# Three of 25 table tiles filled cell by cell with adding transfers from GpSimd

**Profiler page.** The page is one execution under the profiler, slowest core; times in us unless marked ns, Lnnn a source line. Parts: engine busy times, 40 slices in busy tenths (PEclk is TensorE's granted clock), DMA queues, the critical chain, the costliest instruction groups (busy, mean ns, idle before and its releaser), DMA issues. The chain is left out here.

```text
span 4150.6 us, 49764 instructions
## 1 busy us (share of the span) xinstructions
PE 3037.9 (73%) x14357; PEld 2249.9 (54%) x14357; DVE 2544.0 (61%) x4646; ACT 1124.8 (27%) x2266; POOL 1419.2 (34%) x1393
## 2 busy tenths in 40 slices
PE   4335655555556547858898849999979995999598
PEld 2212222222222335637888837777759884888486
DVE  8468888888888553458999851111146666333333
ACT  1111111111111122214555523333325552000122
POOL 4677777777777434437000000000000000011343
PEclk8667777767777868979999959999989998999799
DMA  3467777777777553435344350000014442454433
GB/s 99 145 199 223 225 223 222 225 223 225 223 223 225 168 182 83 67 100 182 157 176 189 148 174 13 6 13 13 6 59 136 142 133 94 164 174 159 116 65 53
DMA packets 259707, 586.67 MB, mean 141 GB/s; under 512 B 45244, under 2 KB 166337, under 8 KB 249633
## 3 DMA queue, kind: packets, MB, share of 16 engines
q0 software_dynamic: 105584, 294.01, 25.8%
q1 hardware_dynamic: 136672, 240.77, 16.4%
q10 hardware_dynamic: 17360, 50.80, 4.0%
HBM read 421.02 MB, written 167.04 MB: 142 GB/s over the span
## 5 line engine op out<-in xcount | busy, mean ns | idle before, releaser
L2097 PE MATMUL gnn_p_msg<-gnn_msg,gnn_ident 128*128 128x512 f32 x928 | 672.9, 892 | 571.8 <-DVE gnn_msg L2185 571.8
L2050 POOL DMA_INDIRECT gnn_got<-kv,gnn_index x928 | 877.0, 945 | 282.6 <-issue 282.6
L2097 PEld LDWEIGHTS gnn_p_msg<-gnn_msg,gnn_ident 128*128 128x128 f32 x928 | 258.2, 292 | 986.1 <-issue 986.1
L2566 PE MATMUL tables_p_pair<-tables_spread,tables_hot 128*128 128x100 f32 x3328 | 396.4, 278 | 19.2 <-DVE tables_spread L2540 18.5
L2566 PEld LDWEIGHTS tables_p_pair<-tables_spread,tables_hot 128*128 128x128 f32 x3328 | 381.8, 193 | 33.3 <-DVE tables_spread L2540 33.2
L2171 DVE TENSOR_TENSOR gnn_prod<-gnn_got,gnn_p_both 128x2048 f32<-128x2048 f32 x116 | 265.4, 2288 | 111.3 <-DMA gnn_got<-kv,gnn_index 111.3
L790 DVE SCALAR_TENSOR_TENSOR ffn_acc<-ffn_pC,ffn_gates,ffn_acc 128x256 f32<-128x256 f32 x200 | 88.9, 480 | 395.5 <-PE ffn_pC L641 395.5
L2827 PE MATMUL gnn_p_sum<-gnn_hs,gnn_edge 128*128 x2500 | 286.3, 277 | 14.3 <-DVE gnn_edge L2856 14.0
L2827 PEld LDWEIGHTS gnn_p_sum<-gnn_hs,gnn_edge 128*128 128x128 f32 x2500 | 283.1, 193 | 18.9 <-issue 18.2
L561 ACT ACTIVATE ffn_h<-ffn_pA,ffn_hb,ffn_hs 128x384 f32<-128x384 f32 (+1 forms) x320 | 197.4, 617 | 352.2 <-PE ffn_pA L611 352.2
L2174 DVE TENSOR_REDUCE gnn_score<-gnn_prod 128x64 f32<-128x2112 f32 x116 | 273.0, 2353 | 8.5
(11 more groups left out here) (423 smaller groups left out, 4750.4 us busy)
## 6 DMA issues: line engine op xcount, KB each, us to landing
weight_table<-tables_weight_slab SPq DMA_DIRECT2D x13, 3200.0 KB, 9.3
count_table<-tables_count_row SPq DMA_DIRECT2D x13, 3200.0 KB, 10.6
slabs<-weight_table SPq DMA_DIRECT2D x25, 1600.0 KB, 7.1
gnn_cell<-count_table ACTq DMA_DIRECT2D x50, 576.0 KB, 3.8
state<-gnn_out SPq DMA_DIRECT2D x116, 136.0 KB
ffn_xs<-by_expert SPq DMA_DIRECT2D x60, 260.0 KB, 3.3
gnn_got<-kv,gnn_index POOLq DMA_INDIRECT x928, 3.7
gnn_cell<-count_table ACTq DMA_DIRECT2D x25, 448.0 KB, 3.4
```

The lines of the kernel that those rows point to most:

```text
L2050: pool.indirect_dma_start(out=got[k][:, r, :], out_offset=None, in_=kv_dram, in_offset=rows_at(index[k][:, r:r + 1])).then_inc(gathered[k] ...
L2097: last = nc.tensor.matmul(p_msg[k][:], ident[:], msg[k][:, r:r + 2].rearrange("p r h d -> p (r h d)"), start=(r == 0), stop=(r == R - 2))
L2566: last = nc.tensor.matmul(at, hot[c % AHEAD][:, r, :], spread[c % AHEAD][:, r, :], start=True, stop=True)
```

**Starting point.**

- median of three runs: 4157.1 us
- the profiled execution, and its span: 4152.18 us, 4150.6 us
- busy over the span: PE, DVE, ACT, POOL: 73%, 61%, 27%, 34%
- tables stage, TensorE's first to last product: 1878.8 to 2379.4 us
- 1940 to 2340 us: PE, DVE, POOL busy: 356.62, 377.53, 29.51 us
- 2420 to 2500 us (front part of ffn1): PE, DVE, POOL busy: 58.27, 47.89, 0.00 us
- 2620 to 3060 us (dense experts): PE, DVE, POOL busy: 411.52, 89.74, 0.10 us

**Task.**

```python
# x: 3125 x 256 nodes; 103125 edges sorted by dst; _layernorm in front of every block
x = x + gnn0(...)                       # attention over the edges
x = x + ffn0(...)                       # 6 experts, two chosen per row
alpha = softmax(leaky_relu(l[row] + r[col], 0.01), axis=1)      # L1_gnn, 4 heads
tmp = einsum('nh,nhd->nd', alpha[:n], xt[col[:n]]); x = x + broadcast(tmp over heads)
x = x + ffn1(...)                       # dense, 8 experts, batch norm folded into scale and bias
num = segment_sum(exp(-lrelu)[:, None] * h[dst], src)           # L2_gnn: per pair (src, dst)
x = x + elu(num / segment_sum(exp(-lrelu), src)); x = x @ W.T + b + x
x = x + relu(segment_sum((x @ W)[src] * edge_weight[:, None], dst) + b)   # L3_gnn
x = x + ffn3(...)                       # 8 experts, two chosen per row
```

**Change tried.**

1. `table_phase` covers 22 tiles, 11 pairs. The cells of tiles 22 to 24 are added to both tables by GpSimd, one transfer of 128 cells for each slot, tile and table: 64 x 3 x 2 = 384. Slots 0 to 21 (132 transfers) are issued in the tables stage behind the neighbours' gathers, slots 22 to 63 (252) in ffn1. Each (table, tile) has a semaphore, and its next transfer is issued once its last has landed.
2. In ffn0 SyncE clears those tiles' part of both tables (2 x 4.9 MB) from a zero tile, behind the stores of x and ahead of the small clears of `by_expert`.
3. `find_slots` works out the 2 x 3 x 64 cell numbers and values (`find_cells`) on VectorE, in group four of the projection xt.
4. ffn1: the fold of the batch norm moves from ahead of the first group to behind the mix of group four, and its square roots to ScalarE's third group. The sum over the four heads becomes two adds in place of one strided reduce.

```diff
@@ moe_phase: GpSimd, ScalarE, VectorE
                 pool.sem_inc(stored, 16)
+                add_more(pool)
...
-                if n_bn:
-                    act.wait_ge(features_loaded, 16 * len(feature_loads))
-                for b in bn:
-                    if b is not None:
-                        act.activation(b[3][:], b[3][:], ACT.Sqrt, bias=epsb[:, 1:2]).then_inc(bn_std, 1)
-                if n_bn:
-                    act.wait_ge(bn_ready, 1)
                 for g in range(GROUPS):
+                    if n_bn and g == GROUPS - 3:
+                        act.wait_ge(features_loaded, 16 * len(feature_loads))
+                        for b in bn:
+                            if b is not None:
+                                act.activation(b[3][:], b[3][:], ACT.Sqrt, bias=epsb[:, 1:2]).then_inc(bn_std, 1)
...
                 act.wait_ge(features_loaded, 16 * len(feature_loads))
+                if n_bn:
+                    act.wait_ge(bn_ready, 1)
                 with act.Fori(0, GROUPS) as g:
...
-                    dve.tensor_reduce(mean[:], mixed[:].rearrange("p t (h d) -> p t d h", h=MIX), AX.X, ALU.add)
+                    dve.tensor_tensor(mixed[:, :, 0:F // 2], mixed[:, :, 0:F // 2], mixed[:, :, F // 2:F], ALU.add)
+                    dve.drain()
+                    dve.tensor_tensor(mean[:], mixed[:, :, 0:F // 4], mixed[:, :, F // 4:F // 2], ALU.add)
...
                 for g in range(GROUPS):
                     mix(g)
+                    if g == GROUPS - 2:
+                        fold_features()
@@ sparse_moe_phase (ffn0): SyncE
+                if clear:
+                    sp.wait_ge(pool_set, 1)
+                    for late_rows in clear[1]:
+                        sp.dma_start(late_rows.rearrange("(p n m) a -> p n (m a)", p=P, m=clear[0].shape[1]),
+                                     clear[0][:].rearrange("p (a m) -> p a m", a=1)
+                                     .to_broadcast([P, LATE * NP // clear[0].shape[1], clear[0].shape[1]]))\
+                            .then_inc(cells_cleared, 16)
                 sp.wait_ge(zero_set, 1)
@@ find_slots and the new transfers
+DENSE = 22
+LATE = TILES - DENSE
+BESIDE_TABLES = 22
...
+            find_cells(dve)
...
+def add_cells(s, tables, cell_at, cell_of, s0, s1):
+
+    added = [[s.sem(f"cells_added{j}_{t}") for t in range(LATE)] for j in range(2)]
+    pool_waited = s.sem("cells_waited")
+
+    def run(pool):
+        for i in range(s0, s1):
+            for j in range(2):
+                for t in range(LATE):
+                    if i > s0:
+                        pool.wait_ge(added[j][t], (i - s0) * 16)
+                        pool.sem_inc(pool_waited, 1)
+                    pool.indirect_dma_start(out=tables[j], in_=cell_of[:, j, t, i:i + 1], in_offset=None,
+                                            out_offset=rows_at(cell_at[:, j, t, i:i + 1]), compute_op=ALU.add)\
+                        .then_inc(added[j][t], 16)
+        for j in range(2):
+            for t in range(LATE):
+                pool.wait_ge(added[j][t], (s1 - s0) * 16)
+                pool.sem_inc(pool_waited, 1)
@@ table_phase
-    PAIRS = TABLE_TILES // 2
+    PAIRS = DENSE // 2
...
+                add_more(pool)
                 pool.wait_ge(neighbours_loaded, 32 * TILES)
```

More of the change, by code:

```diff
@@ L336, in moe_phase @@
 def moe_phase(nc, name, ident_dram, left, right, x_dram, mixed_dram, out_dram, router, gate, w1, hidden_act, w2, w3, b3,
-              inner_norm=None):
+              beside, inner_norm=None):
     Ex, _, H = w1.shape
@@ L444, in moe_phase @@
         HID = Ex * 2 * (MB + 2 * deep)
+        add_more = beside(s)
         banks = [(0, 2), (2, 4), (4, 5)]
@@ L660, in _, with fold_features @@
                 dve.tensor_scalar(before[:], steps[:], 0.0, None, ALU.is_lt)
-                if n_bn:
+                dve.drain()
+                def fold_features():
+                    if not n_bn:
+                        return
                     dve.wait_ge(features_loaded, 16 * len(feature_loads))
@@ L676, in _ @@
                     dve.drain().then_inc(bn_ready, 1)
-                else:
-                    dve.drain()
                 dve.wait_ge(mix_ready, 1)
@@ L807, in sparse_moe_phase @@
 def sparse_moe_phase(nc, name, ident_dram, before_dram, x_dram, out_dram, sorted_dram, router, gate, w1, act_1, b1,
-                     w2, b2, w3, b3, inner_norm=None, slab=None):
+                     w2, b2, w3, b3, inner_norm=None, slab=None, clear=None):
     Ex, _, H = w1.shape
@@ L928, in sparse_moe_phase @@
         base_stored = s.sem("base_stored")
+        cells_cleared = s.sem("cells_cleared")
         all_added = s.sem("all_added")
@@ L1050, in _ @@
                     sp.wait_ge(late_loaded[e], 16)
+                if clear:
+                    sp.wait_ge(cells_cleared, 16 * len(clear[1]))
             @block.gpsimd
@@ L1055, in _ @@
                 pool.memset(ones[:], 1.0)
+                if clear:
+                    pool.memset(clear[0][:], 0.0)
                 pool.iota(steps[:], [[-1, Ex], [1, Ex]], base=0, channel_multiplier=0)
@@ L1489, in _, with ffn0 @@
                 share_out(block_total(dve))
-def ffn0(nc, a, x, out, by_expert):
+def ffn0(nc, a, x, out, by_expert, clear):
     p = "L0_ffn_"
@@ L1496, in ffn0, with ffn1 @@
                      "softmax_top2_softmax", a[p + "expert_w1"], ACT.Relu, a[p + "expert_b1"],
-                     a[p + "expert_w2"], a[p + "expert_b2"], a[p + "expert_w3"], a[p + "expert_b3"])
-def ffn1(nc, a, left, right, x, mixed, out):
+                     a[p + "expert_w2"], a[p + "expert_b2"], a[p + "expert_w3"], a[p + "expert_b3"], clear=clear)
+def ffn1(nc, a, left, right, x, mixed, out, beside):
     p = "L1_ffn_"
@@ L1503, in ffn1 @@
               [(ACT.Relu, *(a[p + n + str(i)] for n in ("b", "g", "be", "m", "v"))) for i in (1, 2)],
-              a[p + "W2"], a[p + "Wo"], a[p + "bo"])
+              a[p + "W2"], a[p + "Wo"], a[p + "bo"], beside)
 def ffn3(nc, a, x, slab, out, by_expert):
@@ L2364, with find_slots @@
 TABLE_TILES = TILES + 1
+DENSE = 22
+LATE = TILES - DENSE
+BESIDE_TABLES = 22
 SLOT_TILES = TABLE_TILES + 2
 NOWHERE = 999.0
-def find_slots(nc, s, natural, links_dram, slots):
+def find_slots(nc, s, natural, links_dram, slots, cell_at, cell_of):
     low, high, weight = slots[:, 0], slots[:, 1], slots[:, 2]
@@ L2376, in find_slots @@
     valid = s.sb("valid", [P, TILES, SLOTS])
+    late = slice(DENSE, TILES)
+    spare = s.sb("spare", [P, SLOTS])
+    node_i = s.sb("node_i", [P, LATE], i32)
+    tile_i = s.sb("tile_i", [P, LATE], i32)
+    row_base = s.sb("row_base", [P, LATE])
+    slab_base = s.sb("slab_base", [P, LATE])
+    source = s.sb("source", [P, LATE, SLOTS])
+    source_i = s.sb("source_i", [P, LATE, SLOTS], i32)
+    column = s.sb("column", [P, LATE, SLOTS])
     slot_set = s.sem("slot_set")
@@ L2381, in gather @@
     def gather(pool):
-        pool.iota(slot[:], [[1, SLOTS]], base=0, channel_multiplier=0, allow_small_or_imprecise_dtypes=True)\
-            .then_inc(slot_set, 1)
+        pool.iota(spare[:], [[-1, SLOTS]], base=NP - 1, channel_multiplier=0, allow_small_or_imprecise_dtypes=True)
+        pool.iota(node_i[:], [[P, LATE]], base=DENSE * P, channel_multiplier=1)
+        pool.iota(tile_i[:], [[1, LATE]], base=DENSE, channel_multiplier=0)
+        pool.iota(slot[:], [[1, SLOTS]], base=0, channel_multiplier=0, allow_small_or_imprecise_dtypes=True)
+        pool.drain().then_inc(slot_set, 1)
         for k in range(TILES):
@@ L2410, in compute, with find_cells, by_tile @@
             dve.drain()
-    return gather, compute
-def table_phase(nc, name, a, slots, count_rows, weight_slabs, xt_dram, left, right_rows):
+            find_cells(dve)
+    def find_cells(dve):
+        wide = [P, LATE, SLOTS]
+        spares = spare[:].rearrange("p (a s) -> p a s", a=1).to_broadcast(wide)
+        def by_tile(v):
+            return v[:].rearrange("p (t a) -> p t a", a=1).to_broadcast(wide)
+        dve.tensor_copy(source[:], link[:, late, :, 0])
+        dve.tensor_scalar(row_base[:], node_i[:], float(NP), None, ALU.mult)
+        dve.scalar_tensor_tensor(slab_base[:], tile_i[:], float(P * NP - P), node_i[:], ALU.mult, ALU.add)
+        dve.drain()
+        dve.tensor_tensor(source[:], source[:], spares, ALU.subtract)
+        dve.drain()
+        dve.tensor_tensor(source[:], source[:], valid[:, late, :], ALU.mult)
+        dve.drain()
+        dve.tensor_tensor(source[:], source[:], spares, ALU.add)
+        dve.drain()
+        dve.tensor_copy(source_i[:], source[:])
+        dve.tensor_tensor(cell_at[:, 0], source[:], by_tile(row_base), ALU.add)
+        dve.drain()
+        dve.tensor_scalar(part[:, late, :], source_i[:], 7, None, ALU.logical_shift_right)
+        dve.drain()
+        dve.tensor_copy(column[:], part[:, late, :])
+        dve.drain()
+        dve.scalar_tensor_tensor(source[:], column[:], float(-P), source[:], ALU.mult, ALU.add)
```

(30 more changed lines are left out.)

**After the run.** New time over old: 0.9877, so faster.

The changed kernel takes 4105.38 us in the median of four runs (4104.45 to 4109.62), the kernel before 4158.46 us over its four: ratio 0.9877, 95% interval 0.9865 to 0.9888, so 53 us less. The profiled execution took 4105.97 us, its span is 4104.4 us, 46.2 us less than the span of before. The profile of before is of the fastest of its runs, which explains most of the gap between 46 and 53.

The account below looks back on a forecast made before the run. VectorE's builds were taken to pace the tables stage. Terms -79 - 4.5 - 5 + 4 = -84.5 us, plus 6 us for contention and a possible tail, gave 4078 us, range 4054 to 4112 us.

Parts of the forecast that it names:

- Two pairs of tiles fewer, 79 us: Tables stage: VectorE sets the pace at 39.6 us a pair; eleven pairs in place of thirteen take 79 us off.
- 132 adding transfers at about 2 us each fit beside the shortened stage: Tables stage, GpSimd: some 340 us are left after the gathers; 132 transfers need 265 us together.
- the 6 us that it had set aside for contention and a tail together: Added to the forecast time: 6 us for contention and a possible tail of the adding transfers.
- with six in flight the landing is covered: Tables stage: ffn0's issue of 1.55 us and landing of 3.9 us assumed; six under way make about 2 us each.
- The strongest way to the other side, 4.5 us a transfer: Tables stage: issue and landing cost 4.5 us a turn, 132 take 594 us, about 4330 us; slower given 0.05.
- The clearing in ffn0 is free: ffn0: clearing 9.8 MB falls where SyncE's queue has about 60 us to spare, so it costs nothing.
- The cell numbers cost 4 us: Projection xt: a dozen small VectorE operations with drains add 4 us on the path.
- The front part of ffn1 gives 9.5 us: Start of ffn1: the square roots' wait goes, 4.5 us; two adds replacing the reduce give 5 us over five groups.
- The 252 transfers of ffn1 are hidden: ffn1: the 252 other adding transfers need some 500 us at most, beside ffn1's 660 us.

**Why the prediction was right, and where it was short.**

The prediction was 4078 us in a range of 4054 to 4112; 4105.4 us lies in the range, at its slow side. The direction and the mechanism were right. The gain was 53 us where 79 were forecast, and one step, the time that the adding transfers need beside the tables, explains most of the difference.

**Two pairs of tiles fewer, 79 us.** Right: VectorE's builds set the pace, and TensorE's products of the stage took 500.6 us before and 422.3 us after, 78.3 us less, at 38.5 and 38.4 us a pair. GpSimd's transfers slowed none of the three VectorE builds.

**132 adding transfers at about 2 us each fit beside the shortened stage.** This is the step that failed, and the main cause of the measured shortfall. The prediction saw 340 us of room, 2.6 us for each; it was 328 us (the first transfer at 1991.9 us, the last count store at 2319.5), 2.5 us for each. They took 2.71 us each, 354 us in all; the last one was issued 27 us behind the stage's last count store, and ffn1 began 39.2 us behind that store in place of 13.3 us: a tail of 25.9 us. With 18 in place of 22 slots beside the tables the gap was 13.05 us again and the kernel took 4075.7 us, 30 us less. That is near the 4078 us of the prediction, in part by luck: the 6 us that it had set aside for contention and a tail together were not needed there, while the smaller terms below came out some 8 us worse.

The step failed in two sizes, both taken from a quieter stage. First, "with six in flight the landing is covered" used the 3.9 us of ffn0. Beside the tables' 3.2 MB stores the landing took up to 23.3 us, and GpSimd waited 74.6 us for the transfer six back. With twelve under way (every other slot added into tables that nobody reads) these waits fell to 2 us and the kernel took 4081.4 us; with six, but the stores cut to 1/25 of their size (most dense cells left out), the landing took 3.9 us at most, the waits fell to 2 us as well and the kernel took 4065.4 us. So it takes both, the big stores and the turn behind six. The Trainium skill, DMA: Bandwidth & Descriptors, section "Issuing engines are not separate DMA queues", says that transfers run on the same 16 DMA engines and interleave whoever starts them; the trace agrees, with 74.6 us of waits beside the stores and 2 without.

Second, the issue itself: 1.55 us in ffn0, but 1.97 us again and again while VectorE builds, and 1.55 at once when VectorE is done (VectorE's last build of the stage starts at 2309.26 us; the issue at 2308.64 us took 1.97, the one at 2310.91 us 1.55). That and 0.3 us between make 2.25 us a transfer even without a landing wait. Alone it would have fitted: 132 x 2.25 = 297 us, done by 2290 us. The neighbours' gathers in the kernel before showed it too: of the 50 the greater part took 1.97 us and others 0.95, and the prediction took their mean of some 1.65 us for a property of the gather, not of the stage.

**The strongest way to the other side, 4.5 us a transfer.** The prediction's rival was that issue and landing slow each transfer's turn under the tables' load and the stage ends 255 us late. Its mechanism is the one that acted; its size was 2.71 us, and the stage ended 26 us late.

**The clearing in ffn0 is free.** Right: from the first product of the projection wo to the first turn in xt it was 393.5 us and is 392.4 us, and no run showed more than 393.0.

**The cell numbers cost 4 us.** The operations took 4.7 us (1865.51 to 1870.19 us on VectorE), and the stretch from xt's first turn to the tables' first product grew by 6.9 us, by 6.2 to 7.0 us in all six kernels that have them. The 2 us more lie in the last group of xt, where VectorE's copies wait 1.33 us each for TensorE in place of 0.9 and less.

**The front part of ffn1 gives 9.5 us.** This is the fold of the batch norm moved back and the sum over the heads as two adds. It gave 4.0 us between the two traces, and putting the old front back cost 4.4 us there and 6 us in the medians, within their intervals. From trace to trace the new front varies between 67.1 and 72.5 us beside transfers, so its size is known to some us only; none reached 9.5. The single terms held (the square roots' wait gone, 2.4 us of reduce now 1.5 with its drain), but a table load of 1.28 us now stands ahead of the first group's square root, and the groups then wait 1.6 us for rows of x and TensorE 1.9 us for the last weights. With the transfers held back from this stretch both waits went and it was 65.6 us; the median did not move beyond its spread (4076.4 against 4075.7 us).

**The 252 transfers of ffn1 are hidden.** Right: the last is issued at 2837.2 us, 146 us before VectorE's last combination starts.

The sum by the traces, then: -78 + 7 + 26 - 4 = -49 us, and 53 measured between the medians; the 4 us between them are of the size by which code that nobody touched moved from profile to profile.

**What to carry to other kernels.**

Work put beside a stage has to be done before the stage is: count how long it takes there, by rows of that stage (its issue beside the busy VectorE, its landing beside the big stores), not by rows of a quiet one, and leave a margin, since an early end costs nothing while a late one is paid nearly us for us (27 us late cost 25.9 here). When such work can be split over two stages, put the cut where the longer stage takes the doubt: 24 transfers moved to ffn1, which had 146 us to spare, gave 30 us here. And where a transfer waits for one a fixed number back, ask for the worst landing in that stage: the depth has to cover it.

**What the runs showed of the hardware.**

An adding transfer of 128 cells of 4 bytes moves next to nothing and yet takes much of the DMA engines' time. Here are the windows 2620 to 2720 us of the kernel before and 2600 to 2700 us of the changed one, both in the dense experts (the last two columns are the DMA engines' busy share and GB/s):

```profile
2620.00:2720.00 100.00, 98.31 (x391) 74.38 (x390) 19.18 (x43) 35.22 (x57) 0.00 (x0) 0.98 0.04 13
```

```profile
2600.00:2700.00 100.00, 98.31 (x391) 74.28 (x390) 19.17 (x43) 35.27 (x57) 83.52 (x55) 0.98 0.63 13
```

55 transfers in 100 us raise the share from 0.04 to 0.63 with 13 GB/s in both: 59 us of all 16 engines for 54 to 55 transfers, about 1.1 us each, or some 17 engine-us for 128 cells. That is not a fixed price: between 1990 and 2340 us of the changed kernel, beside the tables, GpSimd's queue held 13.9% of the 16 engines for 128 transfers, some 6 engine-us each. No run shows why. There SyncE's stores of 58.98 MB took 53.3% of the engines, and 40.1% for the same bytes in the kernel before. In the experts TensorE's busy time is the same to the hundredth, so nothing that the experts need was in their way; in the front part of ffn1, full of loads, it was.

GpSimd's issue of an indirect transfer falls into step with VectorE's one-hot builds. From the timeline of the changed kernel:

```profile
2303.42 1.22 DVE L2633 TENSOR_TENSOR tables_hot<-tables_low_c,tables_iota 128x1024 f32<-128x1024 f32 x1
2304.09 1.97 POOL L2497 DMA_INDIRECT weight_table<-cell_of,cell_at  x1 [0.30 <-issue]
...
2305.69 1.22 DVE L2633 TENSOR_TENSOR tables_hot<-tables_low_c,tables_iota 128x1024 f32<-128x1024 f32 x1
2306.37 1.97 POOL L2497 DMA_INDIRECT weight_table<-cell_of,cell_at  x1 [0.30 <-issue]
```

VectorE's three builds repeat every 2.27 us, and so do the issues, 1.97 us and 0.30 between. That is why an adding transfer (1.55 us elsewhere) and a gather (0.95 us elsewhere) both take 1.97 us there: not a fixed addition, but one issue to a round of builds. With the small stores, where nearly nothing waits for a landing, 103 of the 131 steps from one transfer of the stage to the next are 2.25 to 2.29 us. The Trainium skill, "SBUF — State Buffer", section "SBUF: two separate sides", names a port pair that VectorE and GpSimd share as a lock, and counts a VectorE operation with two inputs in SBUF among its holders, against GpSimd operations that read SBUF; all three builds are of that form. In the attention stage, where VectorE's large products have one input in PSUM, the 928 gathers kept a mean of 0.946 us, which agrees as well. But no run here took VectorE away alone, so the mechanism is argued and not shown.
